# Cross-attention: values times transposed probabilities once per two query tiles, 256 columns wide

**Trace summary.** How to read it: one execution, slowest core, us unless ns; L and a number is a source line. 1 busy time by engine, 2 the same in 40 slices (tenths; PEclk the granted TensorE clock), 3 DMA queues, 4 the chain that set the end, 5 groups by cost and what they waited for, 6 DMA issues and landing times.

```text
span 675.4 us, 12587 instructions
## 1 busy us (share of the span) xinstructions
PE 563.2 (83%) x4407; PEld 446.7 (66%) x4407; DVE 486.8 (72%) x1264; ACT 320.1 (47%) x841; POOL 246.2 (36%) x256
## 2 busy tenths in 40 slices
PE   4408999997799998878898889888888988889983
PEld 2407677776566776657786767777777767768741
DVE  2318988789988877777767777764877678876456
ACT  1104444443344554445665666643546656664232
POOL 4314433225434420434433554232344334441123
PEclk9558999999999999978988999879889899998977
DMA  3672550000000000000000000000000000000001
GB/s 73 77 90 62 71 73 2 1 2 1 1 1 1 1 17 1 3 16 17 17 0 16 16 16 1 17 17 1 17 17 6 11 16 16 1 1 1 1 1 31
DMA packets 19413, 12.34 MB, mean 18 GB/s; under 512 B 2585, under 2 KB 18146, under 8 KB 19362
## 3 DMA queue, kind: packets, MB, share of 16 engines
q1 hardware_dynamic: 18962, 11.52, 9.9%
q10 hardware_dynamic: 400, 0.15, 0.1%
HBM read 10.47 MB, written 1.05 MB: 17 GB/s over the span
## 4 chain that ended last, share of the span: by engine, by line
PE 51%; DVE 26%; ACT 10%; DMA 5%; issue 5%; SPq 1%; POOL 1%; DVEq 0%; POOLq 0%; ACTq 0%
PE bank L609 11%; PE bank L918 7%; PE bank L770 6%; DVE q_high L1079 6%; PE bank L669 5%; PE bank L670 5%; ACT prob_b L501 4%; DVE prob_a L1024 4%; DMA x_sb<-in_x 4%; PE bank L704 3%; PE bank L668 3%; DVE stat_b L1083 3%; PE bank L915 3%; PE bank L947 2%; ACT k_split L450 2%
## 5 line engine op out<-in xcount | busy, mean ns | idle before, releaser
L480 ACT ACTIVATE prob_a<-bank,stat_a 128x32 f32<-128x32 f32 (+15 forms) x128 | 62.1, 487 | 152.2 <-DVE stat_a L1016 151.7
L501 ACT ACTIVATE prob_b<-bank,stat_b 128x544 f32<-128x544 f32 x128 | 91.0, 712 | 68.7 <-DVE stat_b L1083 68.4
L358 POOL TENSOR_SCALAR prob_b<-prob_b,stat_b 128x544 f32<-128x544 f32 x64 | 46.2, 722 | 211.5 <-DVE stat_b L1089 210.8
L1083 DVE TENSOR_REDUCE stat_b<-bank 128x1 f32<-128x544 f32 x128 | 92.1, 719 | 22.2 <-PE bank L770 21.6
L1024 DVE TENSOR_SCALAR prob_a<-prob_a,stat_a 128x32 f32<-128x32 f32 (+15 forms) x128 | 85.7, 670 | 4.5
L770 PE MATMUL bank<-k_split,q_high 128*128 128x272 f32 x256 | 86.6, 355 | 0.0
L609 PE MATMUL bank<-ident,prob_b 128*128 128x128 f32 (+1 forms) x576 | 84.6, 291 | 1.9 <-POOL prob_b L358 1.7
L669 PE MATMUL bank<-kT,q_heads 128*128 128x288 f32 (+11 forms) x256 | 76.4, 383 | 11.5 <-POOL q_pos L342 11.5
L329 POOL TENSOR_TENSOR q_heads<-qT,head_mask 128x512 f32<-128x512 f32 x32 | 33.9, 1060 | 132.2 <-PE bank L670 130.2
L1016 DVE TENSOR_REDUCE stat_a<-bank 128x1 f32<-128x32 f32 (+15 forms) x128 | 54.4, 436 | 35.5 <-PE bank L670 35.1
L918 PE MATMUL bank<-probT_b,v_pair 128*64 128x128 f32 x1024 | 75.3, 293 | 0.0
(11 more groups left out here) (158 smaller groups left out, 1064.2 us busy)
## 6 DMA issues: line engine op xcount, KB each, us to landing
q_rep<-q_scratch SPq DMA_DIRECT2D x8, 256.0 KB
w_pair<-in_L_xattn_Wkv SPq DMA_DIRECT2D x32, 64.0 KB, 2.0
q_rep<-q_scratch SPq DMA_DIRECT2D x8, 192.0 KB
w_pair<-in_L_xattn_Wq SPq DMA_DIRECT2D x16, 64.0 KB, 1.9
w_pair<-in_L_xattn_Wm SPq DMA_DIRECT2D x16, 64.0 KB, 1.9
x_sb<-in_x SPq DMA_DIRECT2D x2, 256.0 KB, 15.5
q_rep<-q_scratch SPq DMA_DIRECT2D x8, 64.0 KB
xwo_sb<-in_L_xattn_Wo SPq DMA_DIRECT2D x1, 512.0 KB
```

The lines of the kernel that those rows point to most:

```text
L480: act.activation(prob_a[gg % 2][:, t, 0:n], bank[:, t, 0:n], ACT.Exp, bias=stat_a[:, 0, gg % 2, t:t + 1], scale=1.0, accum_out=stat_a[:, 1 ...
L501: act.activation(prob_b[i][:, h, :].rearrange("p (c n) -> p c n", c=2), bank[:, 2 * h:2 * h + 2, 0:KH], ACT.Exp, bias=stat_b[:, 0, h:h + 1 ...
L1083: dve.tensor_reduce(stat_b[:, 0, h:h + 1], bank[:, 2 * h:2 * h + 2, 0:KH], AX.XY, ALU.max, negate=True).then_inc(v_maxb, 1)
```

**Starting point.**

| | before |
|---|---|
| median of 3 runs (lowest, highest) | 673.9 us (672.5, 675.28) |
| span of the profiled execution | 675.4 us |
| TensorE matmul busy | 563.2 us (83%) |
| TensorE weight load busy | 446.7 us (66%) |
| VectorE busy | 486.8 us (72%) |
| ScalarE busy | 320.1 us (47%) |
| GpSimd busy | 246.2 us (36%) |
| L918, values by tokens' probabilities: x1024 | 75.3 us, 293 ns each |
| L915, values by memories' probabilities: x128 | 31.6 us, 329 ns each; 46.6 us idle before them |
| chain that ended last | PE 51%, DVE 26%, ACT 10%, DMA 5% |

**Computes.**

```python
xn = (x - mu) * rsqrt(var + EPS) * ln_g + ln_b
q = split_heads(xn @ Wq)
kv = xn @ Wkv
k = split_heads(kv[..., :INNER]); v = split_heads(kv[..., INNER:])
mem = split_heads(memories @ Wm)
k = concatenate([k, mem], axis=2); v = concatenate([v, mem], axis=2)
dots = einsum('bhid,bhjd->bhij', q, k) * DIM_HEAD ** -0.5
out = einsum('bhij,bhjd->bhid', softmax(dots), v)
out = out.transpose(0, 2, 1, 3).reshape(b, n, h * d) @ Wo + bo
```

**Change tried.** The two buffers of transposed probabilities become twice as wide. Each unit still makes its scores, transposes and copies, into the half of the buffers that belongs to it; the products of L915 and L918 are left out in units 0 and 2, and in units 1 and 3 run over 256 columns, both units' queries. The copy of the result to `outT_b` runs once per two units, 256 wide. In bank 6 the result takes columns 0 to 255, the memories' transposes move to 256 to 383 and the memory projections to 0 to 159. The semaphore `a_ob` counts pairs of units, and head 1's transposes wait for it in even units only. `coefT`, used after the cross-attention, now lies in the old `kT` buffers.

```diff
-        probT_b = [sb(f"probT_b{h}", [P, T, P]) for h in range(2)]
-        probTm = sb("probTm", [2 * M, P])
+        probT_b = [sb(f"probT_b{h}", [P, T, 2 * P]) for h in range(2)]
+        probTm = sb("probTm", [2 * M, 2 * P])
...
-        coefT = sb("coefT", [NE, TT * P])
+        coefT = [kT[b][0:NE, :] for b in range(NB)]
...
 ScalarE, unit:
-                copy(probT_b[1][:], bank[:, 5, :].rearrange("p (c n) -> p c n", n=P), a_evb)
+                copy(probT_b[1][:, :, it % 2 * P:(it % 2 + 1) * P], bank[:, 5, :].rearrange("p (c n) -> p c n", n=P), a_evb)
...
-                act.wait_ge(pe_pvb, u + 1)
-                p = slot // T % NP if slot is not None else pg - pg_row[0]
-                copy(outT_b[:, bass.ds(p, 1), it * P:(it + 1) * P], bank[:, 6, 0:P].unsqueeze(1), a_ob)
+                if it % 2 == 1:
+                    act.wait_ge(pe_pvb, pg * 2 + (it + 1) // 2)
+                    p = slot // T % NP if slot is not None else pg - pg_row[0]
+                    copy(outT_b[:, bass.ds(p, 1), (it - 1) * P:(it + 1) * P], bank[:, 6, 0:2 * P].unsqueeze(1), a_ob)
...
 TensorE, unit:
                     if h == 1 and slot != 0:
-                        pe.wait_ge(a_ob, u)
+                        if it % 2 == 0:
+                            pe.wait_ge(a_ob, pg * 2 + it // 2)
+                        else:
+                            pe.wait_ge(v_evm, u)
+                    if h == 1 and it == 1 and (slot is None or slot < NB * NU - T):
+                        pe.wait_ge(v_pj, (pg + 1) * V_PJ + V_MEM)
...
-                pe.wait_ge(v_evb, u + 1)
-                pe.wait_ge(v_evm, u + 1)
-                pe.wait_ge(a_evb, u + 1)
-                if it == 0:
-                    pe.wait_ge(a_pj, pg * A_PJ + A_PJ)
-                    if slot is None or slot < NB * NU - T:
-                        pe.wait_ge(v_pj, (pg + 1) * V_PJ + V_MEM)
-
-                pe.matmul(bank[:, 6, 0:P], vm_pair[k][:], probTm[:], start=True, stop=False, skip_group_check=True)
-                for c in range(T):
-                    for h in range(2):
-                        last = pe.matmul(bank[OWN[h], 6, 0:P], v_pair[k][:, c, OWN[h]], probT_b[h][:, c, :],
-                                         start=False, stop=(c == T - 1), tile_position=(0, XD * h), skip_group_check=True)
-                last.then_inc(pe_pvb, 1)
+                if it % 2 == 1:
+                    pe.wait_ge(v_evb, u + 1)
+                    pe.wait_ge(v_evm, u + 1)
+                    pe.wait_ge(a_evb, u + 1)
+                    if it == 1:
+                        pe.wait_ge(a_pj, pg * A_PJ + A_PJ)
+
+                    pe.matmul(bank[:, 6, 0:2 * P], vm_pair[k][:], probTm[:], start=True, stop=False, skip_group_check=True)
+                    for c in range(T):
+                        for h in range(2):
+                            last = pe.matmul(bank[OWN[h], 6, 0:2 * P], v_pair[k][:, c, OWN[h]], probT_b[h][:, c, :],
+                                             start=False, stop=(c == T - 1), tile_position=(0, XD * h), skip_group_check=True)
+                    last.then_inc(pe_pvb, 1)
...
 VectorE, unit:
-                dve.tensor_copy(probT_b[0][:], bank[:, 4, :].rearrange("p (c n) -> p c n", n=P)).then_inc(v_evb, 1)
+                dve.tensor_copy(probT_b[0][:, :, it % 2 * P:(it % 2 + 1) * P],
+                                bank[:, 4, :].rearrange("p (c n) -> p c n", n=P)).then_inc(v_evb, 1)
...
-                dve.tensor_copy(probTm[:], bank[0:2 * M, 6, P:2 * P]).then_inc(v_evm, 1)
+                dve.tensor_copy(probTm[:, it % 2 * P:(it % 2 + 1) * P], bank[0:2 * M, 6, 2 * P:3 * P]).then_inc(v_evm, 1)
```

More of the change, by code:

```diff
@@ L600, in _ @@
             for b in range(NB):
-                copy(coefT[:, b * S:(b + 1) * S], bank[0:NE, 4 + b, :], a_m)
+                copy(coefT[b], bank[0:NE, 4 + b, :], a_m)
             for t in range(1, TT):
@@ L740, in piece @@
                     memories = ctxT[:, row * M:(row + 1) * M]
-                    pe.matmul(bank[:, n, 2 * P:2 * P + M], w_pair[k][:, 3, :], memories, start=True, stop=True)
-                    pe.matmul(bank[0:M, n, 3 * P:4 * P], memories, w_pair[k][:, 3, :], start=True,
+                    pe.matmul(bank[:, n, 0:M], w_pair[k][:, 3, :], memories, start=True, stop=True)
+                    pe.matmul(bank[0:M, n, P:2 * P], memories, w_pair[k][:, 3, :], start=True,
                               stop=True).then_inc(pe_pj, 1)
@@ L867, in unit @@
                     if h == 1:
-                        last = transpose_to(bank[0:2 * M, 6, P:2 * P], prob_b[it % 2][:].rearrange("p h n -> p (h n)")[:, S:S + 2 * M])
+                        last = transpose_to(bank[0:2 * M, 6, 2 * P:3 * P], prob_b[it % 2][:].rearrange("p h n -> p (h n)")[:, S:S + 2 * M])
                     last.then_inc(pe_trb, 1)
@@ L874, in unit @@
                         pe.wait_ge(a_pj, (NP + 1) * A_PJ + A_Q)
-                        pe.wait_ge(a_ob, NU)
+                        pe.wait_ge(a_ob, NP * 2)
                         for t in range(T):
@@ L904, in unit @@
                         pe.wait_ge(a_pj, NB * NP * A_PJ)
-                        pe.wait_ge(a_ob, u)
+                        pe.wait_ge(a_ob, pg * 2)
                     wo_b(range(NP - 1), (it, ))
-                pe.wait_ge(v_evb, u + 1)
-                pe.wait_ge(v_evm, u + 1)
-                pe.wait_ge(a_evb, u + 1)
-                if it == 0:
-                    pe.wait_ge(a_pj, pg * A_PJ + A_PJ)
-                    if slot is None or slot < NB * NU - T:
-                        pe.wait_ge(v_pj, (pg + 1) * V_PJ + V_MEM)
-                pe.matmul(bank[:, 6, 0:P], vm_pair[k][:], probTm[:], start=True, stop=False, skip_group_check=True)
-                for c in range(T):
-                    for h in range(2):
-                        last = pe.matmul(bank[OWN[h], 6, 0:P], v_pair[k][:, c, OWN[h]], probT_b[h][:, c, :],
-                                         start=False, stop=(c == T - 1), tile_position=(0, XD * h), skip_group_check=True)
-                last.then_inc(pe_pvb, 1)
+                if it % 2 == 1:
[10 more added lines that the diff above has]
+                    last.then_inc(pe_pvb, 1)
                 if slot == 3:
@@ L934, in _ @@
                         unit(b * NP + p, p % 2, b, it, b * NU + p * T + it)
-            pe.wait_ge(a_ob, NB * NU)
+            pe.wait_ge(a_ob, NB * NP * 2)
             wo_b((NP - 1, ), range(T))
@@ L980, in _ @@
             for t in range(TT):
-                last = pe.matmul(bank[:, 4 + t // 4, (t % 4) * P:(t % 4 + 1) * P], coefT[:, t * P:(t + 1) * P],
+                last = pe.matmul(bank[:, 4 + t // 4, (t % 4) * P:(t % 4 + 1) * P], coefT[t // T][:, (t % T) * P:(t % T + 1) * P],
                                  be_sb[:], start=True, stop=True)
@@ L1066, in piece @@
                     for h in range(2):
-                        dve.tensor_copy(k_split[k][OWN[h], h, MEMORIES[h]], bank[OWN[h], n, 2 * P:2 * P + M]).then_inc(v_pj, 1)
+                        dve.tensor_copy(k_split[k][OWN[h], h, MEMORIES[h]], bank[OWN[h], n, 0:M]).then_inc(v_pj, 1)
                     for h in range(2):
                         dve.tensor_copy(vm_pair[k][M * h:M * (h + 1), OWN[h]],
-                                        bank[0:M, n, 3 * P + XD * h:3 * P + XD * (h + 1)]).then_inc(v_pj, 1)
+                                        bank[0:M, n, P + XD * h:P + XD * (h + 1)]).then_inc(v_pj, 1)
                     dve.wait_ge(v_pj, pg * V_PJ + 2)
@@ L1073, in piece @@
                     for h in range(2):
-                        dve.tensor_tensor(k_split[k][OTHER[h], h, MEMORIES[h]], bank[OWN[h], n, 2 * P:2 * P + M],
+                        dve.tensor_tensor(k_split[k][OTHER[h], h, MEMORIES[h]], bank[OWN[h], n, 0:M],
                                           k_split[k][OWN[h], h, MEMORIES[h]].bitcast(F32), ALU.subtract).then_inc(v_pj, 1)
```

**Predicted.** TensorE seemed to bound a steady pass, with the path through VectorE's list at the waits; 1.04 - 0.36 - 0.15 = +0.5 us per pass, some 13 passes, +6.5 us, about 1 us given back: 679 us, range 660 to 689 us.

**After the run.** The edit cost 2.0% of the run time.

| | before | after |
|---|---|---|
| median (lowest, highest) | 673.2 us (670.44, 675.28) | 683.95 us (678.47, 686.83) |
| span of the profiled execution | 675.4 us | 685.1 us |
| TensorE matmul busy | 563.2 us | 560.2 us |
| TensorE weight load busy | 446.7 us | 413.6 us |
| VectorE, ScalarE, GpSimd busy | 486.8, 320.1, 246.2 us | 485.9, 315.7, 246.7 us |

The kernel became slower: ratio 1.0195, 95% interval 1.0139 to 1.0252. The forecast was 679 us, slower by about 0.8%.

What follows compares the result with a forecast made beforehand.

Steps and rivals of the forecast that it cites:

- The wide product costs about 2.45 us, 1.04 us more: Product of L915 and L918 at twice the columns: 2.45 us against 1.41 us; in unit 3 on the path.
- saves only their fixed part: Products of two units merged into one of twice the columns: only 0.35 us less per two units.
- The wait of 2.40 us before unit 2's product moves instead of vanishing: TensorE's 2.40 us wait hangs on VectorE's list, so it moves before unit 3's transposes; only 0.36 us gained.
- 0.36 us is gained before the transposes of unit 3 and 0.15 us in unit 0: Gains subtracted from unit 3's 1.04 us growth, leaving +0.5 us per pass; unit 0's was 0.29 us at most.
- The slack: Unit 3: GpSimd's normalisation ends at 568.14, transposes start at 568.50; unit 0: 578.03 and 578.32.
- The strongest way to the other side is the clock: TensorE: splitting long idle stretches may keep the clock up, about 662 us; chance of faster by over 0.5%: 0.32.
- it grows into idle time: Product of unit 1: grows by 1.04 us into TensorE's idle time, adding nothing to the sum per pass.
- about 1 us in the first and last passes: First and last passes: give back about 1 us of the +6.5 us from some 13 steady passes.

**Why the prediction was right in direction and too small.**

A pass is the work for one pair of heads, 16 in all; its four tiles of 128 queries are units 0 to 3. Twelve ordinary passes of each kernel's one profiled execution were measured. Their shortest is called the pass at full clock, because the others fell in part into low clock.

The main cause of the measured outcome: the product of unit 3, the last tile of a pass, grew from 1.41 to 2.50 us, and it stands on the path, in TensorE's list directly ahead of the next pass's scores, transposes and memory projection, for which VectorE waits. With this product alone put back to 128 columns the shortest pass fell from 21.58 to 20.51 us and the kernel from a ratio of 1.0195 to one of 0.9872. With units 2 and 3 alone sharing a product, in a complete computation, the ratio was 1.0302.

- **The wide product costs about 2.45 us, 1.04 us more.** Right: 2.50 us, 1.09 us more. The 16 instructions over the tokens took 1.88 us for 256 columns and 1.02 us for 128, so 128 more columns cost 54 ns per instruction. The Trainium skill, "TensorE: Matmul & The Clock Gate", section "Back-to-back issue gap", gives an isolated gap that grows by one cycle of 2.4 GHz per column, 53 ns for 128 columns; the trace agrees. Merging two products saves only their fixed part, 2 x 1.41 - 2.50 = 0.32 us for two units (the prediction said 0.35 us; its own numbers, 2 x 1.41 - 2.45, make 0.37).
- **The wait of 2.40 us before unit 2's product moves instead of vanishing.** Right. TensorE now stood before the scores and transposes of unit 3, 1.51 and 0.86 us, together 2.37 us. With one of VectorE's casts of Q cut to a column, a pass became 1.3 us shorter in the kernel before as in the changed one: the path hung on VectorE's list in both.
- **0.36 us is gained before the transposes of unit 3 and 0.15 us in unit 0, so the change costs 0.5 us a pass.** This is the step that failed, two terms of the sum that were too large. With no products in units 0 and 2 and that of unit 3 at its old width, the shortest pass took 20.51 us, and 20.50 us in the kernel before: the removed products were worth nothing at full clock. The slack was read from the end of GpSimd's normalisation of head 0. The transposes start only 0.14 us after that end, so the head start was smaller than read. And the transposes of head 1 need VectorE's normalisation, which in the changed kernel was still running (551.29 + 0.50 = 551.79) when TensorE had begun with head 0 (551.37). The first transpose of head 1 followed the last of head 0 after 0.24 us, where the three before it had followed after 0.11 us each, as all did before the change. So the nine transposes took 1.31 us in unit 3 and 1.41 us in unit 1, in place of 1.14 and 1.16 us. In unit 1 they started 0.15 us earlier in the pass, and VectorE's cast of Q came 0.14 us later after them; in unit 3 they started 0.13 us earlier and took 0.17 us longer. The price is +1.07 to +1.14 us a pass at full clock in place of +0.5, so 14 us in place of 6.5 over the 13 passes that the prediction counted.
- **The strongest way to the other side is the clock: shorter idle stretches may keep it up.** The mechanism exists; for the change as a whole it was too weak to turn the sign. In the two profiled executions the mean granted clock from 290 to 600 us was 0.93 before and 0.95 after; ordinary passes lay on the mean 1.34 us above the shortest before (21.84 against 20.50) and 0.51 us above it after (22.09 against 21.58). So these passes became only 0.25 us longer on the mean, where between the two kernels with the smaller cast, both at a clock of 0.98 or above, they became 1.06 us longer. That this hid a part of the cost is shown for these single executions only. By the ratios the change costs 2.0% in both pairs, and over whole executions the clock of the kernel before scattered from 0.910 to 0.944 and that of the changed kernel from 0.921 to 0.932.
- **What fills the idle stretch.** What keeps the clock up is the other half of the change, the wide product of unit 1, which grows into the idle stretch ahead of unit 3. With units 0 and 1 paired and units 2 and 3 left alone the kernel took 657.54 us, ratio 0.9841, at a clock of 0.99; with only units 2 and 3 paired it took 691.09 us, ratio 1.0302, at 0.90. With unit 1's product alone put back to 128 columns, and unit 0's part left out, the changed kernel took 696.22 us, ratio 1.0433, at 0.88. The prediction said of this product only that it grows into idle time, and missed that this has a value of its own.

That 679 us came so near to the 683.95 us measured is in part luck. The pass at full clock grew by twice what was forecast; in the profiled execution the clock then gave most of that back, and 5.2 us of the 9.7 us between the two profiled executions came ahead of the first pass and after the last memory projection, where kernels of nearly the same work differ by as much.

What stays open: the prediction gave back about 1 us in the first and last passes, and no run shows this term. Why the clock of the changed kernel is higher in one profiled execution than that of the kernel before, and whether it is so on the mean, is not shown either.

**What to carry to other kernels.**

Merging work into larger pieces saves its fixed part but delays the last piece: look at what stands behind it in the same engine's list, and merge where the engine waits anyway, not right ahead of what the next stage begins with. A wait that hangs on another engine's list moves when what waited is removed; before counting it as a gain, follow all inputs of the next instruction, not only the first. Where the clock follows idle stretches, work that fills one can be worth more than its absence: here the half of the change that filled one made the kernel 1.6% faster than before, and the other half made it 3.0% slower.

**What the runs showed of the hardware.**

Less work for TensorE made the kernel slower. The changed kernel with unit 1's product cut to 128 columns took 696.22 us, 1.0433 of the kernel before, against 1.0195 for the changed kernel as it is. TensorE then stood 2.58 us in one piece ahead of unit 3, where the changed kernel stood 1.51 us; after it the granted clock fell to the lower of its two levels, 1.2 GHz (0.51 of full from 578.2 to 585 us), and nine transposes took 2.15 us in place of 1.31. Over 290 to 600 us the mean clock was 0.88 against 0.95.

Six kernels can be compared by the longest idle piece between the projection of unit 2 and the transposes of unit 3 in their ordinary passes. Three with shorter pieces had the higher mean clocks: 1.36 us with 0.99 (units 0 and 1 paired), 1.54 us with 0.99 (the change with unit 3's product at 128 columns) and 1.51 us with 0.95 (the change). Three with longer pieces had the lower: 2.42 us with 0.93 (before), 2.58 us with 0.90 (units 2 and 3 paired) and 2.58 us with 0.88 (the change with unit 1's product at 128 columns). The step from 0.99 to 0.95 at nearly the same piece shows that the piece is not all of it. The two kernels with the smaller cast had pieces of at most 1.14 and 0.80 us, at 0.99 and 0.98. The Trainium skill, "TensorE: Matmul & The Clock Gate", section "HAM oscillation — how this bites in real kernels", describes a loop in which a wait in every iteration makes TensorE start each time at the low clock; this case agrees in part, with the means above.

Not every such wait was followed by low clock: in the kernel before, with 2.31 to 2.42 us in eleven of twelve ordinary passes, four passes still took only 20.50 to 20.59 us. So an average over passes, not the longest wait, tells what the clock costs: 1.34 us a pass there.
